# A routed expert layer on one core: gathers dealt out between POOL's weight pieces, scatters moved behind the last expert

**Profile.** One profiled execution on the slowest core, in us unless ns is written; L12 is line 12 of the kernel. 1 busy time (PEld: TensorE's weight loads), 2 busy tenths in 40 slices (PEclk: granted clock), 3 DMA queues, 4 the chain that ended last, 5 costly groups with the idle time before them and its releaser, 6 DMA issues.

```text
span 213.2 us, 3870 instructions
## 1 busy us (share of the span) xinstructions
PE 196.2 (92%) x1209; PEld 172.1 (81%) x1209; DVE 106.0 (50%) x306; ACT 82.7 (39%) x224; POOL 134.6 (63%) x118
## 2 busy tenths in 40 slices
PE   8699998999999944599999999999999999999992
PEld 6378996888988742589898899889888898889872
DVE  0677997954444210425443445435566544444484
ACT  2565673489432110223333233223333234324470
POOL 8200006499898778999999999999233474114700
PEclk9999999999999975599999999999999999999999
DMA  6998221999980336326436445400502211100725
GB/s 145 410 375 311 97 98 52 341 308 362 346 344 28 101 104 93 50 98 200 149 121 196 153 126 171 149 28 25 197 27 75 52 48 54 49 28 25 279 118 198
DMA packets 14402, 32.66 MB, mean 153 GB/s; under 512 B 2384, under 2 KB 7632, under 8 KB 14256
## 3 DMA queue, kind: packets, MB, share of 16 engines
q1 hardware_dynamic: 10704, 25.17, 34.8%
q0 software_dynamic: 2128, 5.64, 9.5%
q10 hardware_dynamic: 1552, 1.61, 2.3%
HBM read 25.45 MB, written 6.96 MB: 152 GB/s over the span
## 4 chain that ended last, share of the span: by engine, by line
PE 67%; DVE 10%; DMA 8%; another core or an unknown queue 6%; issue 3%; ACT 3%; SPq 1%; DVEq 0%; POOLq 0%
PE gu L1162 23%; PE gu L1171 11%; PE ya L1199 6%; PE ht L1178 6%; PE ya L1200 5%; PE ya L1201 5%; DMA x<-x_t 3%; DVE w_all L842 2%; DMA rows<-expert_rows 2%; PE xt L1142 2%; DMA rows<-cond_rows,src_i 2%; DVE hid L867 1%; DMA expert_rows<-rows,dst_i 1%; PE ya L1194 1%
## 5 line engine op out<-in xcount | busy, mean ns | idle before, releaser
L1162 PE MATMUL gu<-w_all,xs_hi 128*128 (+2 forms) x276 | 72.1, 384 | 0.1
L867 DVE TENSOR_TENSOR hid<-gu,sg 128x256 f32<-128x256 f32 x46 | 19.5, 424 | 70.9 <-ACT sg L606 69.3
L1162 PEld LDWEIGHTS gu<-w_all,xs_hi 128*128 128x128 f32 x276 | 47.7, 192 | 4.6 <-issue 0.3
L457 POOL TENSOR_TENSOR w_all<-raw,w_all 128x1024 fp32r<-128x1024 f32 (+2 forms) x15 | 46.9, 3139 | 2.8 <-DVE w_all L855 2.7
L606 ACT ACTIVATE sg<-gu 128x256 f32<-128x256 f32 x46 | 17.7, 385 | 78.6 <-PE gu L1171 65.6
L451 POOL DMA_INDIRECT rows<-cond_rows,src_i x22 | 22.4, 1020 | 32.1 <-DVE src_i L823 26.0
L1171 PE MATMUL gu<-w_all,xs_lo 128*128 (+1 forms) x138 | 41.1, 379 | 0.0
L1199 PE MATMUL ya<-w_all,h_hi 128*128 (+1 forms) x115 | 39.0, 339 | 1.6 <-DVE h_lo L882 1.2
L473 POOL DMA_INDIRECT expert_rows<-rows,dst_i x21 | 20.8, 991 | 28.5 <-DVE hid L867 11.8
L1178 PE MATMUL ht<-ident,hid 128*128 128x128 f32 x138 | 26.7, 275 | 7.4 <-DVE hid L867 5.2
L1200 PE MATMUL ya<-w_all,h_hi 128*128 (+1 forms) x115 | 33.0, 287 | 0.0
(11 more groups left out here) (189 smaller groups left out, 262.2 us busy)
## 6 DMA issues: line engine op xcount, KB each, us to landing
raw<-expert_weights SPq DMA_DIRECT2D x6, 896.0 KB, 5.5
raw<-expert_weights SPq DMA_DIRECT2D x6, 640.0 KB, 5.3
raw<-expert_weights SPq DMA_DIRECT2D x6, 512.0 KB, 4.5
expert_rows<-zeros SPq DMA_DIRECT2D x1, 2048.0 KB
rows<-expert_rows SPq DMA_DIRECT2D x4, 512.0 KB, 5.2
cond_rows<-c_rows ACTq DMA_DIRECT2D x4, 256.0 KB, 2.1
raw<-x_t SPq DMA_DIRECT2D x1, 1024.0 KB, 4.8
out_t<-raw SPq DMA_DIRECT2D x4, 256.0 KB, 2.3
```

Of the source, the lines that this page charges most:

```text
L457: return nc.gpsimd.tensor_tensor(lo_part(e, cols), from_raw(e)[:, cols], as_f32(hi_part(e, cols)), ALU.subtract)
L867: nc.vector.tensor_tensor(hid[i % HBUFS][:, :].rearrange("p (a b) -> p a b", b=P), bank[:, :].rearrange("p (a k b) -> p a k b", k=2, b=P)[ ...
L1162: nc.tensor.matmul(out, stay_hi[:, kc * P:(kc + 1) * P], moving(at, part + first + kc * P, n), start=kc == 0 and part == HI_COLS, stop=False)
```

**Old kernel.**

- Time, median of 3 runs (lowest, highest): 217.43 us (216.16, 218.66)
- The profiled execution: 215.68 us, span 213.2 us
- PE busy: 196.2 us, 92% of the span
- POOL busy: 134.6 us, 63%
- DVE, ACT busy: 106.0 us, 82.7 us
- PE busy in 70 to 80 us, 80 to 88 us: 6.84 of 10 us, 2.83 of 8 us
- Granted clock there: 0.85, 0.50
- ACT: idle of SiLU put down to "remote": 13.0 us in two waits, the longest 9.5 us

**Computes.**

```python
# cond: a linear layer with a low-rank adapter for each batch entry
c = x @ W.T + scaling[a] * ((x @ A[a].T) @ Bm[a].T)      # 1024 tokens x 256
r = softmax_integer(c @ w_gate.T)                        # 8 experts
top_w, top_i = top_k(r, 2); top_w /= top_w.sum(-1)
for e in range(8):                                       # hidden width 704
    h = silu(c @ w1[e].T) * (c @ w3[e].T)
    out += combine[:, e:e + 1] * (h @ w2[e].T)
return x + out
```

**Change tried.** The gathers of slots 6 to 22 are spread: four among the pieces of each of experts 2, 3 and 4, two among those of expert 5, one and two among those of 6 and 7. Within expert 2 and 3, one gather stands behind the first piece and three behind the second. VectorE subtracts the third pieces of experts 2 and 3 in items 8 and 13. All 21 scatters stand behind expert 7, each at least 44 items of hidden values after the start instead of 42.

```diff
-FETCHED = {2: (CLEAR, 9), 3: (9, SLOTS)}            # CLEAR is 6, SLOTS is 23
-SCATTERED = {4: (0, 2), 5: (2, 4), 6: (4, 5), 7: (5, 7)}
-PACE = 42
+FETCHED = {2: (CLEAR, 10), 3: (10, 14), 4: (14, 18), 5: (18, 20), 6: (20, 21), 7: (21, SLOTS)}
+SHARED_AT = {8: 2, 13: 3}
+PACE = 44
...
-            def beside_piece(e, k):
-                if e in SCATTERED and SCATTERED[e][0] + k < SCATTERED[e][1]:
-                    scatter(SCATTERED[e][0] + k)
+            def fetch(e, n):
+                if FETCHED[e][0] + n < FETCHED[e][1]:
+                    gather(FETCHED[e][0] + n)
...
             for e in (2, 3):
-                for k in range(len(PIECES)):
+                for k in range(len(PIECES) - 1):
                     pool.wait_ge(whi_ready, len(PIECES) * e + k + 1)
                     ins = low(e, k)
-                    if k < 2 and from_raw(e) is raw:
+                    if from_raw(e) is raw:
                         ins.then_inc(raw_free[k], 1)
+                    fetch(e, k)
+                for n in range(2, 4):
+                    fetch(e, n)
+                pool.wait_ge(whi_ready, len(PIECES) * (e + 1))
+                pool.wait_ge(third_ready, e - 1)
                 tail_low(e).then_inc(w_ready, 1)
-                for s in range(*FETCHED[e]):
-                    gather(s)
...                                                  # experts 4 to 7
                 high(0)
+                fetch(e, 0)
                 for k in range(len(PIECES)):
                     if k < 2:
                         high(k + 1)
+                        fetch(e, 1 + 2 * k)
                     steps += 1
                     pool.wait_ge(whi_step, steps)
                     ins = low(e, k)
                     if k < 2:
                         ins.then_inc(raw_free[k], 1)
-                        beside_piece(e, k)
+                        fetch(e, 2 + 2 * k)
                 tail_low(e).then_inc(w_ready, 1)
-                beside_piece(e, 2)
+                fetch(e, 5)
...
-            for s in range(SCATTERED[EXPERTS - 1][1], SENT):
+            for s in range(SENT):
                 pool.wait_ge(hid_done, s + PACE)
                 scatter(s)
...                                                  # VectorE, item i
+                if i in SHARED_AT:
+                    expert_lo(SHARED_AT[i], 2).then_inc(third_ready, 1)
```

More of the change, by code:

```diff
@@ L280, in moe_kernel @@
         second_ready = sem("second_ready")
+        third_ready = sem("third_ready")
         w_ready = sem("w_ready")
```

**Effect.** Change in run time: -5.3%.

The changed kernel takes 205.41 us (median of 4 runs, 204.69 to 206.30), the kernel before 216.8 us beside it (4 runs). The ratio of the two is 0.9466, with a 95% interval of 0.9388 to 0.9543. The span of the profiled execution fell from 213.2 to 203.0 us, by 10.2 us.

A forecast was written before the change was run, and what follows sets the result against it. TensorE was taken to bound the kernel wherever its weights and rows are there, at 6.80 us a slot. The sum was 217.4 - 12.5 + 0.5 + 1.0 = 206.4 us, range 203.5 to 211.5 in 8 of 10 cases.

The forecast's parts named there:

- these 12.5 us coming back: From 68.22 to 94.31 us two slots, 13.6 us of work, take 26.1 us; breaking up fourteen gathers regains 12.5 us.
- The reason given for the wait: After 70 us ScalarE seemed to wait for its next instructions, which come by DMA, while fourteen gathers ran.
- VectorE's subtractions: VectorE gets two subtractions of 1.39 us; 0.5 us was charged in all.
- Mostly hidden: VectorE's two added subtractions of 1.39 us were expected to be mostly covered by other work, costing 0.5 us in all.
- The first wait: ScalarE's wait in the stretch after 70 us: three gathers beside it should leave 1 us of it.
- The late wait: A 3.5 us wait near 174 us, also behind a row of indirect transfers, was counted as unchanged.
- POOL's times: POOL was to reach expert 4 some 12 us earlier and finish experts 2 and 3 about 6 us later.

**Why the prediction was right, and which steps of it were not.**

**The main cause is shown: the row of fourteen gathers.** In the kernel before, POOL issued fourteen gathers in a row, one every 1.25 us from 66.8 to 84.1 us. During them ScalarE twice stood idle though the matmuls that made its operands had ended, the second time for 9.5 us; TensorE took 26.1 us for two slots that take 13.6 us, and 12.5 us were lost. With the gathers dealt out, the same two slots take 13.59 us. Restoring only the row in the changed kernel brought 215.89 us, against 205.41 us. Moving the row 16.5 us later in the kernel before moved the waits with it (217.17 us). The forecast of 206.4 us rests on these 12.5 us coming back, and they did.

**The reason given for the wait was wrong.** The forecast said that ScalarE looked to be waiting for its next instructions. With 39 small instructions put ahead of its program, which would move the end of every block of instructions, both waits stayed at the same two items and the kernel took 216.11 us. The Trainium skill's page "Runtime: NRT & Kernel Launch", section "Instruction fetch mechanics", states that an engine's instructions come in blocks of 256 and that crossing into a new block is mostly hidden. The trace agrees so far: no wait of ScalarE went with its place in the program, and from 75 to 90 us, where the longer wait lies, no instructions were moved at all.

**What came late were TensorE's signals.** TensorE tells ScalarE by a semaphore that a product is there, and the trace records when the semaphore is raised. In the kernel before, three products ended at 71.70, 74.17 and 81.97 us; their signals are recorded at 75.33, 86.65 and 86.85 us, and the SiLUs started at 75.35, 86.68 and 87.22 us. TensorE's signals to VectorE were late as well: down products that ended at 72.74 and 79.41 us were signalled at 83.82 and 86.77 us. All these signals come in the order of TensorE's program. None of ScalarE or VectorE is recorded late there: two results of VectorE that ended at 76.26 and 77.63 us were signalled at 76.27 and 77.64 us. TensorE itself went on and started further matmuls from 77.77 to 81.77 us. The other kernels with fourteen in a row show the same; with the row moved 16.5 us later, products that ended at 90.23 and 94.15 us were signalled at 100.34 and 103.34 us. In the changed kernel no signal of TensorE is recorded more than 0.6 us late between 60 and 160 us. So the row doesn't stop ScalarE: it delays what TensorE reports, and ScalarE waits for that.

What the row blocks on that way isn't settled. The trace models the ends of matmuls, so it doesn't tell a late last write from a late signal, and whether the recording of the trace plays a part wasn't tested. With a quarter of the bytes in the row the kernel took 214.67 us and the two slots 24.9 us, so bytes explain little; the number of transfers, their 128 rows each, or their own signals are left, and weren't told apart. The Trainium skill's page "DMA: Bandwidth & Descriptors", section "Anatomy of one DMA — SWDGE (gpsimd) path", splits a transfer into a fixed part of about 2.0 us and bytes / 436e3. By that, the 128 KB of a gather make up about 0.3 us, an estimate from the page. The last gather of the row agrees in that its bytes hardly count: it lands in 4.8 us with all of them and with a quarter. Those 4.8 us lie above the 2.3 us that the page's sum gives as an estimate; dealt gathers land in 2.7 to 2.8 us.

**The dealing doesn't carry the gain alone.** The forecast's sum took all 12.5 us for the dealing of the gathers and counted nothing for what would limit the kernel next. With the gathers alone dealt out the kernel took 212.33 us (ratio 0.9801, 0.9724 to 0.9879): once TensorE no longer lost 12.5 us it caught up with POOL and waited 6.3 us for the weights of the later experts. With the gathers dealt out and the scatters moved, but the third pieces still with POOL, it took 210.62 us: no wait for weights, but POOL came 3.8 us later to the scatters and issued seven in a row, which cost 6.5 us. The whole change makes 205.41 us. The gathers dealt out and the third pieces shared, with the scatters left in place, was not run, so what the move of the scatters brings by itself is open.

**VectorE's subtractions: 0.5 us forecast, 1.4 us measured.** "Mostly hidden" holds for the first, which moved nothing. The second ran at 64.3 us in an item that also has a copy of a slot's result, ahead of which it stands; TensorE waited 1.2 us for that copy and the next slot began 1.4 us later, the whole length of the subtraction. The line from TensorE's timeline in the changed kernel:

```profile
66.30 0.38 PE L1206 MATMUL ya<-w_all,h_hi 128*128 x1 [1.21 <-DVE rows L893]
```

The two subtractions paid for themselves all the same: with them back on POOL the kernel was 5.2 us slower.

**The first wait: 1.0 us forecast, none measured.** The forecast left 1.0 us of ScalarE's first wait beside three gathers in a row. They cost nothing that the starts of the items show.

**The late wait: forecast unchanged, measured 1.0 us more.** Five indirect transfers stand in a row there in both kernels: two fetches of shares and scatters 13 to 15 before (170.2 to 176.3 us), scatter 12, the two fetches and scatters 13 and 14 after (161.2 to 167.3 us). The two slots there took 14.16 us before and 15.12 us after. Why the second row costs more wasn't tested.

**POOL's times were rough.** POOL reached expert 4 not 12 but 15.6 us sooner (68.49 against 84.06 us), and expert 3 ended not 6 but about 2 us later (68.6 against 66.6 us). Neither changed the sum. By the measured terms the span should fall by 12.5 - 1.4 - 1.0 = 10.1 us, and it fell by 10.2 us. That the forecast time came within 1.0 us is in part luck. The forecast charged 0.9 us too little for the subtractions and 1.0 us too little for the late wait, against 1.0 us too much for the first wait: it gives a gain of 11.0 us, the measured terms 10.1 us, and the medians lie 11.4 us apart. The next limit, late weights and longer rows of scatters, was left out of the sum, and the shared subtractions, which the sum counted as a cost alone, helped to keep it away.

**What to carry to other kernels.**

Count how many indirect transfers POOL issues back to back, in every stretch, scatters that catch up after a delay included: long rows can delay the signals of an engine that has nothing to do with them, and the profile names no releaser for the wait ("remote", "unknown queue"). Where an operand had long been made, compare the end of the instruction that made it with the time at which its semaphore is recorded: that tells whether the waiting engine or the signal is late. Put a piece of POOL's work between the transfers; three gathers or four scatters in a row cost nothing here. When a long wait is taken out, ask who was hidden behind it: here the producer of weights had 12.5 us to spare only while the wait stood, so taking its load off belonged to the same change.

**What the runs showed of the hardware.**

What a row of indirect transfers issued 1.25 to 1.3 us apart cost TensorE, by the starts of its slots:

| in a row | kernel | lost |
|---|---|---|
| 3 gathers | changed, 63.6 to 67.8 us | none seen |
| 4 scatters | changed, 136.6 to 141.5 us | none seen (three slots across it 20.58 us, from 128.60 to 149.18) |
| 5, two of them fetches of shares | before; changed | 14.16 - 13.6 = 0.6 us; 15.12 - 13.6 = 1.5 us |
| 7 scatters | changed, but third pieces kept by POOL | 6.5 us |
| 14 gathers | before | 12.5 us |
| 14 gathers, a quarter of the bytes | before, otherwise | 24.9 - 13.6 = 11.3 us |

ScalarE's own instructions kept their length in these waits (a SiLU of 128x256 took 0.38 us before, in and after them); they started late, behind late signals of TensorE. The signal of one product came 12.5 us late in the row of fourteen (74.17 to 86.65 us) and that of another 3.6 us late in the row of seven (146.99 to 150.56 us). What holds the signals was not found.
